# A graph network's product stage with ScalarE's squares and GpSimd's scatters reordered, and its node stage with one copy moved to GpSimd

### Which function is being tuned?

```python
h = jnp.einsum('nf,hfd->hnd', x, W)
e = jax.nn.leaky_relu(a_s[:, src] + a_d[:, dst], 0.2)     # edges and one loop per node
alpha = exp(e - m[dst]) / den[dst]                        # softmax over the edges of a node
agg = sum over heads of g_h * segment_sum(h_h[src] * alpha[:, None], dst)
res = agg + gw @ bias_gat + x
ln = ln_gamma * (res - mu) * jax.lax.rsqrt(var + LN_EPS) + ln_beta
x = _layernorm(x + ln @ Wo.T + bo)
```

### Which lines change?

In the product stage ScalarE's squares stand behind the four copies of the first bank instead of ahead of them. GpSimd scatters a block one turn later, as the first step of its turn. The scatters and the gathers get index tiles of their own, which VectorE fills at the end of its turn instead of ahead of the accumulation. In the node stage the copy of each block's last-edge numbers goes from VectorE to GpSimd, behind its copy of the factor.

```diff
--- before.py
+++ after.py
@@ -949,7 +949,8 @@
         b_sums = sem("b_sums")
         b_means = sem("b_means")
         b_out = [sem(f"b_out{s}") for s in range(2)]
-        b_idx = sem("b_idx")
+        b_get_idx = sem("b_get_idx")
+        b_put_idx = sem("b_put_idx")
         b_rows = [sem(f"b_rows{s}") for s in range(2)]
         b_sq = sem("b_sq")
         NQ = H // 2
@@ -965,7 +966,8 @@
             trows = sb("trows", [P, 2, TB, ROW], stack=ph)
             squares = sb("squares_b", [P, 2, D], stack=ph)
             rowsum = sb("rowsum", [P, 2, TB], stack=ph)
-            note = sb("note", [P, 2, TB], I32, stack=ph)
+            get_idx = sb("get_idx", [P, 2, TB], I32, stack=ph)
+            put_idx = sb("put_idx", [P, 2, TB], I32, stack=ph)
 
             with nc.Block() as block:
                 @block.sync
@@ -998,11 +1000,11 @@
                     def fetch(b, s, q):
 
                         hold(pool, b_rowsum, b - 1, pool_gate)
-                        hold(pool, b_idx, b + 1, pool_gate)
+                        hold(pool, b_get_idx, b + 1, pool_gate)
                         for t in range(TB):
                             nc.gpsimd.indirect_dma_start(
                                 out=trows[:, s, t, :], out_offset=None, in_=node_tab[:, :],
-                                in_offset=bass.IndirectOffsetOnAxis(ap=note[:, s, t:t + 1], axis=0),
+                                in_offset=bass.IndirectOffsetOnAxis(ap=get_idx[:, s, t:t + 1], axis=0),
                                 bounds_check=N - 1, oob_is_err=False).then_inc(b_rows[s], 16)
 
                     def finish(b, s, q):
@@ -1019,13 +1021,14 @@
                     def put(b, s, q):
 
                         hold(pool, b_sq, TB * (b + 1), pool_gate)
+                        hold(pool, b_put_idx, b + 1, pool_gate)
                         for t in range(TB):
                             nc.gpsimd.indirect_dma_start(
-                                out=node_tab[:, :], out_offset=bass.IndirectOffsetOnAxis(ap=note[:, s, t:t + 1], axis=0),
+                                out=node_tab[:, :], out_offset=bass.IndirectOffsetOnAxis(ap=put_idx[:, s, t:t + 1], axis=0),
                                 in_=grow[:, s, t, :], in_offset=None,
                                 bounds_check=N - 1, oob_is_err=False).then_inc(b_out[s], 16)
                     hold(pool, b_pad, 3, pool_gate)
-                    pipeline(pool, EB, 2, 2, [(4, finish), (0, split), (3, fetch), (4, put)])
+                    pipeline(pool, EB, 2, 2, [(5, put), (4, finish), (0, split), (3, fetch)])
                     hold(pool, b_out[0], 16 * TB * ((EB + 1) // 2), pool_gate)
                     hold(pool, b_out[1], 16 * TB * (EB // 2), pool_gate)
 
@@ -1061,7 +1064,7 @@
                             nc.scalar.activation(squares[:, t % 2, :], grow[:, s, t, 0:D], ACT.Square,
                                                  bias=grow[:, s, t, MEAN:MEAN + 1],
                                                  accum_out=grow[:, s, t, SQ:SQ + 1]).then_inc(b_sq, 1)
-                    pipeline(act, EB, 2, 2, [(0, split), (4, square), (1, init), (3, evacuate)])
+                    pipeline(act, EB, 2, 2, [(0, split), (1, init), (4, square), (3, evacuate)])
 
                 @block.vector
                 def _(dve):
@@ -1112,12 +1115,17 @@
 
                     link(nc.vector.tensor_copy(cwo_hi[:, :, :], cwo[:, :, :]))
                     link(nc.vector.tensor_tensor(cwo_lo[:, :, :], cwo[:, :, :], cwo_hi[:, :, :].bitcast(FP32), ALU.subtract))
-                    def indices(b, s, q):
+                    def get_indices(b, s, q):
+
+                        wait_reuse(dve, b_rows[s], 16 * TB * q)
+                        nc.vector.tensor_copy(get_idx[:, s, :], scatter_to[:, bass.ds(b * TB, TB)]).then_inc(b_get_idx, 1)
+
+                    def put_indices(b, s, q):
 
                         wait_reuse(dve, b_out[s], 16 * TB * q)
-                        nc.vector.tensor_copy(note[:, s, :], scatter_to[:, bass.ds(b * TB, TB)]).then_inc(b_idx, 1)
+                        nc.vector.tensor_copy(put_idx[:, s, :], scatter_to[:, bass.ds(b * TB, TB)]).then_inc(b_put_idx, 1)
                     dve.wait_ge(b_pad, 3)
-                    pipeline(dve, EB, 2, 2, [(4, means), (3, indices), (1, accumulate), (2, scan)])
+                    pipeline(dve, EB, 2, 2, [(4, means), (1, accumulate), (2, scan), (2, get_indices), (4, put_indices)])
 
                 @block.tensor
                 def _(pe):
@@ -1278,7 +1286,12 @@
                         hold(pool, c_rows[s], 16 * (q + 1), pool_gate)
                         hold(pool, c_out[s], 16 * q, pool_gate)
                         nc.gpsimd.tensor_copy(xo[:, s, :, D:D + 1], rin[:, s, :, DINV:DINV + 1]).then_inc(c_dinv_put, 1)
-                    blocks(pool, SL, [(0, residual), (0, put_factor)])
+
+                    def indices(b, s, q, last):
+                        nc.gpsimd.tensor_copy(last_sb[:, bass.ds(b, 1), :],
+                                              rin[:, s, :, LAST:LAST + 1].rearrange("p t o -> p o t").bitcast(I32)
+                                              ).then_inc(c_ids, 1)
+                    blocks(pool, SL, [(0, residual), (0, put_factor), (0, indices)])
 
                 @block.tensor
                 def _(pe):
@@ -1349,14 +1362,6 @@
 
                 @block.vector
                 def _(dve):
-                    def indices(g, r, q):
-                        if r % TB == 0:
-                            s = r // TB
-                            dve.wait_ge(c_rows[s], 16 * (q + 1))
-                            nc.vector.tensor_copy(last_sb[:, bass.ds(SL * q + s, 1), :],
-                                                  rin[:, s, :, LAST:LAST + 1].rearrange("p t o -> p o t").bitcast(I32)
-                                                  ).then_inc(c_ids, 1)
-
                     def res_low(g, r, q):
                         if r % 2 == 1:
                             dve.wait_ge(c_rt_hi, PU * q + r // 2 + 1)
@@ -1402,7 +1407,7 @@
 
                             nc.vector.scalar_tensor_tensor(shift[:, s, :], mv2[:, s, :, 0], -1.0, rstd2[:, s, :],
                                                            ALU.mult, ALU.mult).then_inc(c_shift, 1)
-                    pipeline(dve, NT, U, U, [(0, indices), (2, res_low), (OUT_LAG + 1, add_residual),
+                    pipeline(dve, NT, U, U, [(2, res_low), (OUT_LAG + 1, add_residual),
                                              (OUT_LAG + 2, stats2), (OUT_LAG + 3, aggregate2),
                                              (2, scale), (OUT_LAG + 5, scale2),
                                              (OUT_LAG + 6, shifts2)])
```

### What does the profiler show before the change?

The page is one execution under the profiler, slowest core; times in us unless marked ns, Lnnn a source line. Parts: engine busy times, 40 slices in busy tenths (PEclk is TensorE's granted clock), DMA queues, the critical chain, the costliest instruction groups (busy, mean ns, idle before and its releaser), DMA issues. The chain is left out here.

```text
span 3812.3 us, 69909 instructions
## 1 busy us (share of the span) xinstructions
PE 3146.0 (83%) x16813; PEld 2494.4 (65%) x16813; DVE 2552.1 (67%) x6488; ACT 1815.2 (48%) x4341; POOL 1915.9 (50%) x1798
## 2 busy tenths in 40 slices
PE   7999999719888888888888884876686555999999
PEld 5777777517776777777677773776675454666665
DVE  5766666575555555555555553999998454888888
ACT  3777777602222222222222221665566454777777
POOL 6555555122444444444444444443444776777775
PEclk8999999859889889988988997999999766999999
DMA  6777777501111111111111112876786797677776
GB/s 210 271 272 273 271 271 272 186 15 40 48 47 53 50 50 50 47 47 47 54 48 50 52 42 81 288 274 240 244 305 240 204 229 204 200 219 217 219 218 197
DMA packets 264737, 604.55 MB, mean 159 GB/s; under 512 B 41097, under 2 KB 136850, under 8 KB 264550
## 3 DMA queue, kind: packets, MB, share of 16 engines
q1 hardware_dynamic: 198526, 464.76, 36.3%
q0 software_dynamic: 65856, 139.12, 13.3%
q10 hardware_dynamic: 296, 0.00, 0.0%
HBM read 409.45 MB, written 237.08 MB: 170 GB/s over the span
## 5 line engine op out<-in xcount | busy, mean ns | idle before, releaser
L1079 DVE SCALAR_TENSOR_TENSOR acc<-bank,beta_cols_sb,acc 128x256 f32<-128x256 f32 x1176 | 506.7, 479 | 688.8 <-PE bank L1140 420.4
L1138 PE MATMUL bank<-w_hi,hi 128*128 128x512 f32 x1568 | 670.5, 428 | 193.6 <-ACT acc L1044 181.4
L1139 PE MATMUL bank<-w_lo,hi 128*128 128x512 f32 x1568 | 657.5, 419 | 0.0
L1140 PE MATMUL bank<-w_hi,lo 128*128 128x512 f32 x1568 | 651.9, 416 | 0.0
L1138 PEld LDWEIGHTS bank<-w_hi,hi 128*128 128x128 f32 x1568 | 323.1, 206 | 282.6 <-ACT acc L1044 200.8
L1044 ACT ACTIVATE acc<-bank,beta_cols_sb 128x256 f32<-128x256 f32 x392 | 163.4, 467 | 670.6 <-PE bank L1140 664.1
L1595 POOL DMA_INDIRECT gin_e<-gcn_tab,lidx_e x392 | 400.2, 1021 | 159.6 <-issue 138.2
L1012 POOL TENSOR_TENSOR grow<-grow,trows 128x1028 f32<-128x1028 f32 x49 | 117.0, 2388 | 709.0 <-DVE grow L1102 650.6
L1616 PE MATMUL bank<-wc,rt_e 128*128 128x256 f32 x1568 | 404.3, 380 | 0.0
L1140 PEld LDWEIGHTS bank<-w_hi,lo 128*128 128x128 f32 x1568 | 322.7, 206 | 73.4
L1139 PEld LDWEIGHTS bank<-w_lo,hi 128*128 128x128 f32 x1568 | 323.7, 206 | 67.9
(11 more groups left out here) (243 smaller groups left out, 7821.9 us busy)
## 6 DMA issues: line engine op xcount, KB each, us to landing
node_tab<-nrow SPq DMA_DIRECT2D x98, 520.0 KB, 3.8
rin<-node_tab SPq DMA_DIRECT2D x98, 520.0 KB, 4.6
x_tab<-xo SPq DMA_DIRECT2D x98, 520.0 KB, 2.9
xn<-in_x SPq DMA_DIRECT2D x98, 512.0 KB, 3.7
xin<-in_x SPq DMA_DIRECT2D x98, 512.0 KB, 5.2
x1in<-x_tab SPq DMA_DIRECT2D x98, 512.0 KB
out_x<-xo_e SPq DMA_DIRECT2D x98, 512.0 KB, 2.7
gcn_tab<-trow SPq DMA_DIRECT2D x49, 520.0 KB, 5.2
```

Of the source, the lines that this page charges most:

```text
L1079: nc.vector.scalar_tensor_tensor(acc[:, t % 2, h, :], bank[n][:, h * D:(h + 1) * D], beta_cols_sb[:, 2 * n + h, bass.ds(u, 1)], acc[:, t % ...
L1138: nc.tensor.matmul(bank[n][:, :], hi[:, s, a, e], w_hi[:, a, w], start=a == 0, stop=False)
L1139: nc.tensor.matmul(bank[n][:, :], hi[:, s, a, e], w_lo[:, a, w], start=False, stop=False)
L1140: last = nc.tensor.matmul(bank[n][:, :], lo[:, s, a, e], w_hi[:, a, w], start=False, stop=a == A - 1)
```

### How long did it take before?

| what | before |
|---|---|
| median of 3 runs | 3797.18 us (3782.53 to 3801.77) |
| profiled execution | 3814.12 us, span 3812.3 us, granted clock 0.907 |
| TensorE busy | 3146.0 us (83%) |
| VectorE busy | 2552.1 us (67%) |
| ScalarE busy | 1815.2 us (48%) |
| GpSimd busy | 1915.9 us (50%) |

### Faster or slower?

Change in run time: -8.8%.

| what | before | after |
|---|---|---|
| median | 3791.97 us, 4 runs (3782.53 to 3801.77) | 3458.93 us, 4 runs (3456.43 to 3461.0) |
| profiled span | 3812.3 us | 3459.2 us |
| product stage, from GpSimd's first fill to its first fill of the next stage | 850.9 to 2369.5: 1518.5 us | 850.6 to 2062.9: 1212.3 us |
| node stage, from there to VectorE's first fill of the stage behind | to 2950.5: 581.0 us | to 2599.0: 536.1 us |

The ratio is 0.9121, with a 95% interval of 0.9094 to 0.9149: 333 us less, where 330 us were forecast. By the two traces the product stage gave 306 us (forecast 262) and the node stage 45 us (forecast 68).

What follows compares the result with a forecast made beforehand. TensorE was taken to set the product stage's pace, and VectorE was busy 546.99 of 570 us in the node stage. Gains of 262 + 68 = 330 us took 3797 to 3467 us, 8 times in 10 between 3400 and 3560.

Steps and rivals of the forecast that it cites:

- the node stage's term: Node stage: moving VectorE's last-edge copy to GpSimd frees up to 78.9 + 28.9 = 108 us, some 40 kept: gain 68 us.
- The hole: Product stage: TensorE idles 3.95 us a block until ScalarE, after four squares, copies the first product out of PSUM; 49 blocks.
- The slow clock behind the hole: Product stage: after TensorE's idle time the granted clock is 0.50 for 2.80 us, about 1.4 us lost a block.
- The later squares and scatters: Product stage: squares behind the last accumulation and scatters a turn later, where GpSimd was idle, should cost nothing.
- DMA or the loop over the slots: Node stage: DMA, at 0.76, or the loop over four slots was expected to keep some 40 of VectorE's 108 us.

### Why the total was right, and the node stage's term wrong

The main cause is the hole on TensorE in the product stage. Before, TensorE stopped in 46 of 49 blocks for 3.94 us in the mean (181.4 us in all), because the copy that frees its first bank stood on ScalarE behind four squares, and these waited for GpSimd's sum of an older block. After, the copy comes first and TensorE is busy for 1090.00 of 1090.00 us from 870 to 1960 us. The stage went from 1518.5 to 1212.3 us, 6.25 us a block. With the squares alone put back, the hole returned at 8.3 us and the kernel took 3946.93 us in one run, longer than before the change.

**The hole: right.** The prediction took 3.95 us a block from the timeline of one block, 194 us in all. Over the whole stage TensorE's idle time fell by 177 us.

**The slow clock behind the hole: right in kind, too small.** The prediction counted 1.4 us a block, 69 us in all, from one stretch of 2.80 us at a granted clock of 0.50 (1.2 GHz). The same 5488 matmuls kept TensorE busy for 129 us less after the change, 2.6 us a block. The next three blocks of the trace before have stretches of 3.2, 6.3 and 6.5 us at about 0.50, so the block that was read was a mild one. One block was read where the stage's mean was wanted: a mean clock of 0.90 over 1410 us is a tenth of that time lost, some 141 us. The prediction took that mean to say that some slow clock has other causes and would stay, and this was wrong too: in these four blocks the clock fell only late in TensorE's idle time of about 4 us or just behind it, and with no idle time it is 1.00 from 870 to 1960 us.

**The later squares and scatters "should not be on the path": true of the whole change, but the prediction passed over what makes it true.** With the squares alone moved the kernel took 3625.47 us, and its product stage 1388.6 us instead of 1212.3. Later squares mean later scatters, and VectorE's index copy stood ahead of its accumulations and waited for them to land (3.11 us, then 2.22 us for the copy itself). The scatters a turn later, with index tiles of their own filled at the end of VectorE's turn, take that wait away, and are together worth 176 us (1388.6 to 1212.3); what each of the two is worth was not measured. Without the squares' move they cost 187 us. Neither part is worth the sum; the gain belongs to them together.

**The node stage: 68 us forecast, a small gain measured.** The prediction took the 79 us that VectorE spent on the copy of the last-edge numbers and the 28.9 us that it idled ahead of it as the gain, less some 40 us that DMA or the loop over the slots would keep. With that copy alone moved to GpSimd the ratio was 0.9966 (0.9941 to 0.9991), about 13 us, and two steps of the reading failed. First, the 28.9 us were one wait of 28.8 us at the start of the stage, for the first load; the change only moved it to the next instruction (30.0 us, for ScalarE's first evacuation). It was counted as time that the change would save in the course of the stage; the list of waits has the number of times beside the total. Second, a mean of 857 ns (832 over the whole stage) was taken for the price of the copy. The shortest copy took 128 ns and the median 139; the longest took 2352 ns, as long as GpSimd's sum beside it (2382 ns). The mean was waiting, and waiting moves.

The traces show what was waited for. In the trace before, 41 of the 98 copies took longer than 300 ns; each of them began while one of GpSimd's sums ran, and ended within 0.04 us of that sum's end. In the trace after, the same holds for 61 of the 98 shifts, another VectorE instruction of four numbers a partition, and with the copy gone from VectorE the shift took 692 ns in the mean instead of 373. With the edits of the product stage alone, where the code of the node stage is that of before, the copy was 264 ns and the shift 534, and the stage took 538.6 us instead of 581.0. In all eight traces of this case the node stage, less what VectorE spent on the copy and the shift, is 460 to 469 us, while the two took between 32.6 and 118.1 us: the stage went by these waits. Cutting GpSimd's sum into four pieces shortened the longest shift from 2194 to 691 ns and the stage by 35.0 us, more than the move of the copy did. The stage took 501.1 us then, so neither DMA nor the loop over the slots, for which the prediction kept back 40 us without a row, held it at 536.

The shift reads two SBUF operands. The Trainium skill, SBUF — State Buffer, in "Who interferes with whom", says that a VectorE instruction with two SBUF inputs contends with a GpSimd instruction that reads SBUF, over a shared pair of ports that is an exclusive lock. The trace agrees: four numbers a partition took up to 2194 ns beside a sum of 2381 ns, and 691 ns at most beside sums of 733 ns. The multiply-add into y, which takes one of its operands from PSUM, stayed at 467 to 477 ns. The copy has one SBUF operand, and waited as the shift did.

So the total of 330 us for a measured 333 was right in part by luck: one term was too small (262 for 306 us) and the other too large (68 us). The occasion of the first measurement added to it: there before took 3791.97 us, elsewhere 3760.66, and the gain there was 306 us (3760.66 to 3454.42). The profile of before from that first occasion had the dear copies (81.5 us in all, against 25.9). What sets how the copies fall against the sums, and whether they account for the whole 31 us between the two medians, stays open.

### What carries over to other kernels?

A step in an in-order engine's turn that waits for an older block holds up everything behind it, so put what frees the pacing engine's bank first; then follow what the step you moved now releases later, down to the next in-order list, since here that second step was worth 176 of 306 us. Price what a hole costs from the mean over the stage and not from one block, as the slow clock behind it varied from 2.8 to 6.5 us in four blocks. When the mean of a tiny instruction is several times its shortest time, look for the other engine's instruction with which its long ones end. Moving the tiny instruction elsewhere saved little here, about 13 us, as another one waited in its place, and shortening the instruction that it waited for saved 31 us more.

### What did the runs show of the hardware?

- An idle time of about 4 us on TensorE was followed by 2.8, 3.2, 6.3 and 6.5 us at about 1.2 GHz in four successive blocks; without idle time the clock stayed at 2.4 GHz for all of 1090 us.
- VectorE's instructions of four numbers a partition took 125 to 2352 ns beside one GpSimd sum of 2382 ns, and those over 300 ns that began in a sum ended within 0.04 us of its end. The same stage with the same code took 581.0 or 538.6 us; 40 of these 42 us lay in the copies and shifts.
- A scatter issued at 1518.60 us had landed only when VectorE's wait for it ended, at 1523.27 us: 4.7 us.
